# Graph network on one core: edges sorted by source on VectorE inside the weighted sum, no scatter stage, and an attention that gathers its rows

## What was changed

The order by source no longer comes from ranks. At the start of the weighted sum every edge becomes one 32-bit code (source bin, destination, place in the bin), read as a float; with padding there are 2^19 codes, 4096 in each of the 128 partitions. A bitonic sort runs on VectorE between the groups of the weighted sum: 78 compare passes (a minimum and a maximum over 128x2048 each) within the partitions in turns 0 to 5 (a turn is 16 groups), then seven merges of 1 to 7 far passes and 12 near ones. Between far and near passes the codes go through DRAM to swap partitions and columns, 14 times, queued by ScalarE. Then the codes are spelt into the table of edge ends. VectorE and TensorE also count the cells of the later tile stage during the weighted sum. `push_rows` is gone; the first update stores the 40-element node rows to DRAM, and the attention loads the ends of a group and gathers 512 rows by four indirect transfers of GpSimd. TensorE reads the node terms directly, without GpSimd's copies.

```diff
+SLOT_BITS = 12
+WIDTH = 1 << SLOT_BITS
+RUN_BITS = 5
+ORDERED = P * WIDTH
+LOCAL_BITS = P.bit_length() - 1
+NODE_BITS = 14
+BIN_AT = LOCAL_BITS + NODE_BITS
+MARK = 1 << 28
+NO_EDGE = MARK | (P - 1) << BIN_AT
...
-        vector, tensor, scalar = first_update_parts(nc, k, ctx)
+        vector, tensor, scalar, far_ready = first_update_parts(nc, k, ctx)
+        far_stored = k.sem("far_stored")
         block = ctx.enter_context(nc.Block())
+
+        @block.sync
+        def _(sp):
+            sp.wait_ge(far_ready, 1)
+            whole, last = node_rows(k.far_dram)
+            sp.dma_start(whole, k.far_rows[:, 0:BINS - 1, :]).then_inc(far_stored, 16)
+            sp.dma_start(last, k.far_rows[0:LAST, BINS - 1, :]).then_inc(far_stored, 16)
+            sp.wait_ge(far_stored, 32)
...
+FIRST_PASSES = [(merge, bit) for merge in range(1, SLOT_BITS + 1) for bit in range(merge - 1, -1, -1)]
+PASSES_A_TURN = 13
+SWAPPING = MOVING
+MERGES = range(SLOT_BITS + 1, ORDERED.bit_length())
+SWAPS = 2 * len(MERGES)
+SPELLING = SWAPPING + 2 * SWAPS
+SPELT = 1024
+SPELLS = WIDTH // SPELT
...
-            sp.dma_start(k.place_i[:], k.src_dram.rearrange("(p t) -> p t", p=P)).then_inc(src_loaded, 16)
+            sp.dma_start(k.place_i[:], k.in_src.rearrange("(p t) -> p t", p=P)).then_inc(src_loaded, 16)
+            sp.dma_start(codes[0][:, 0:COLS].bitcast(I32), k.in_dst.rearrange("(p t) -> p t", p=P)).then_inc(dst_loaded, 16)
...
+            own_bits = [c[:, 0:COLS].bitcast(I32) for c in codes]
+            order.step(dve.tensor_scalar(own_bits[1], k.place_i[:], LOCAL_BITS, BIN_AT,
+                                         ALU.logical_shift_right, ALU.logical_shift_left))
+            order.step(dve.tensor_scalar(own_bits[0], own_bits[0], LOCAL_BITS, None, ALU.logical_shift_left))
+            order.wait()
+            order.step(dve.tensor_tensor(own_bits[0], own_bits[0], own_bits[1], ALU.bitwise_or))
+            order.wait()
+            order.step(dve.tensor_scalar(own_bits[1], k.place_i[:], P - 1, MARK, ALU.bitwise_and, ALU.bitwise_or))
+            order.wait()
             cut_bins(dve, sort, k, q)
             dve.sem_inc(bins_ready, 1)
+            order.step(dve.tensor_tensor(own_bits[0], own_bits[0], own_bits[1], ALU.bitwise_or))
+            order.step(dve.memset(codes[0][:, COLS:WIDTH], unpack("<f", pack("<I", NO_EDGE))[0]))
...
+            def compare(bit, source, target):
+
+                pairs, out = (c[:].rearrange("p (a c b) -> p a c b", c=2, b=1 << bit) for c in (source, target))
+                order.wait()
+                order.step(dve.tensor_tensor(out[:, :, 0, :], pairs[:, :, 0, :], pairs[:, :, 1, :], ALU.min))
+                order.step(dve.tensor_tensor(out[:, :, 1, :], pairs[:, :, 0, :], pairs[:, :, 1, :], ALU.max))
+
+            def quarters(tile, bit):
+
+                return tile[:].rearrange("p (a c d b) -> p a c d b", c=2, d=2, b=1 << (bit - 1))
+
+            def turn_half(bit, tile):
+
+                half = tile[:].rearrange("p (a c b) -> p a c b", c=2, b=1 << bit)[:, :, 1, :]
+                order.wait()
+                order.step(dve.tensor_scalar(half, half, -1.0, None, ALU.mult))
+
+            def turn_quarters(bit, source, target):
+
+                order.wait()
+                for c in range(2):
+                    order.step(dve.tensor_scalar(quarters(target, bit)[:, :, c, 1 - c, :],
+                                                 quarters(source, bit)[:, :, c, 1 - c, :], -1.0, None, ALU.mult))
+                    if source is not target:
+                        order.step(dve.tensor_copy(quarters(target, bit)[:, :, c, c, :],
+                                                   quarters(source, bit)[:, :, c, c, :]))
+
+            def first_pass(n):
+
+                merge, bit = FIRST_PASSES[n]
+                source, target = codes[n % 2], codes[(n + 1) % 2]
+                if bit == merge - 1:
+                    if merge == 1:
+                        turn_half(1, source)
+                    elif merge < SLOT_BITS:
+                        turn_quarters(merge, source, source)
+                    else:
+                        turn_half(SLOT_BITS - 1, source)
+                        order.wait()
+                        order.step(dve.tensor_scalar(source[:], source[:], row_sign[:, 0:1], None, ALU.mult))
+                compare(bit, source, target)
+
+            def far_pass(merge, n):
+
+                top, odd = merge - SLOT_BITS + RUN_BITS, (merge - SLOT_BITS) % 2
+                source, target = codes[(n + odd) % 2], codes[(n + 1 + odd) % 2]
+                if n == 0 and merge < MERGES[-1]:
+                    turn_quarters(top, codes[1], codes[odd])
+                elif n == 0:
+                    turn_half(top - 1, codes[1])
+                compare(top - 1 - n, source, target)
+
+            def near_pass(n):
+
+                compare(SLOT_BITS - 1 - n, codes[(n + 1) % 2], codes[n % 2])
+
+            def order_codes(i, s):
+
+                if s == 0:
+                    order.wait()
+                    order.restart()
+                if i < RANKING and i * PASSES_A_TURN + s < len(FIRST_PASSES) and s < PASSES_A_TURN:
+                    first_pass(i * PASSES_A_TURN + s)
+                    if i * PASSES_A_TURN + s == len(FIRST_PASSES) - 1:
+                        order.wait()
+                        dve.sem_inc(stretch_ordered, 1)
+                n = (i - SWAPPING) // 2
+                if i <= SWAPPING or (i - SWAPPING) % 2 == 0 or n >= SWAPS:
+                    return
+                merge = MERGES[n // 2]
+                count = SLOT_BITS if n % 2 else merge - SLOT_BITS
+                if s == 0:
+                    dve.wait_ge(codes_swapped, 16 * PER * (n + 1))
+                if s < count:
+                    if n % 2:
+                        near_pass(s)
+                    else:
+                        far_pass(merge, s)
+                elif s == count and n + 1 < SWAPS:
+                    order.wait()
+                    if n % 2:
+                        order.step(dve.tensor_copy(codes[0][:], codes[1][:]))
+                        order.wait()
+                    dve.sem_inc(stretch_ordered, 1)
+
+            def spell(c):
+
+                cut = slice(c * SPELT, (c + 1) * SPELT)
+                code = codes[1][:, cut].bitcast(I32)
+                ends = spelt_ends(c)
+                order.wait()
+                order.step(dve.tensor_scalar(spelt[:], code, BIN_AT - LOCAL_BITS, (P - 1) << LOCAL_BITS,
+                                             ALU.logical_shift_right, ALU.bitwise_and))
+                if c >= 2:
+                    dve.wait_ge(ends_stored, 16 * (c - 1))
+                order.step(dve.tensor_scalar(ends[:, :, 0], code, P - 1, None, ALU.bitwise_and))
+                order.step(dve.tensor_scalar(ends[:, :, 1], code, LOCAL_BITS, (1 << NODE_BITS) - 1,
+                                             ALU.logical_shift_right, ALU.bitwise_and))
+                order.wait()
+                order.step(dve.tensor_tensor(ends[:, :, 0], ends[:, :, 0], spelt[:], ALU.bitwise_or))
+                order.wait()
+                dve.sem_inc(ends_spelt, 1)
+
+            def list_bins(i, n=RING):
+
+                cell.restart()
+                far_off, out = listed_bin[:, 0, 0:n * PER], listed_bin[:, 1, 0:n * PER]
+                local = k.local[:, bass.ds(i * (RING * PER), n * PER)]
+                cell.step(dve.scalar_tensor_tensor(far_off, local, P - 1.0, local, ALU.subtract, ALU.mult))
+                cell.wait()
+                cell.step(dve.tensor_scalar(out, far_off, 0.5, float(2 * P), ALU.is_gt, ALU.mult))
+                cell.wait()
+                cell.step(dve.tensor_tensor(out, out, src_bin[:, 0:n * PER], ALU.add))
+                cell.wait()
+
+            def mark_bins(i, s, again):
+
+                b = s % SLOTS
+                if again or s >= SLOTS:
+                    dve.wait_ge(bins_counted[b], i * (RING // SLOTS) + s // SLOTS)
+                dve.tensor_tensor(bin_hot[b][:], spread(iota[:, 0:BINS], 1, PER),
+                                  spread(listed_bin[:, 1, s * PER:(s + 1) * PER], 2, BINS), ALU.is_equal
+                                  ).then_inc(bins_marked[b], 1)
...
+                own_steps.step(dve.tensor_scalar(src_bin[:, s * PER:(s + 1) * PER], rows[s][:, :, 0].bitcast(I32),
+                                                 LOCAL_BITS, None, ALU.logical_shift_right))
...
+            def one_turn(i, again, n=RING, ordered=False):
+
+                if again:
+                    list_bins(i - 1)
                 for s in range(n):
                     select(i, s, again)
-                dve.sem_inc(local_kept, 1)
-
-            one_turn(0, False)
-            with loop(dve, 1, RANKING) as i:
-                one_turn(i, True)
+                    if again:
+                        mark_bins(i - 1, s, not ordered or i > 1)
+                    if ordered:
```

(157 more changed lines are left out.)

306 lines of the change are left out of this document (53 added, 253 removed).

## What the kernel has to compute

```python
def L0(x, src, dst, norm, W, b):                 # weighted sum, by dst
    return relu(segment_sum(norm[:, None] * x[src], dst) @ W + b)

def L1(h, src, dst, w, fc_w, fc_b, bias):        # attention of 4 heads, grouped by src
    hp = einsum("nf,hfo->hno", h, w)
    e = leaky_relu(a_src[:, src] + a_dst[:, dst] + fc_b, 0.2)
    att = softmax of e over the edges of one src
    return mean over heads of segment_sum(att * hp[:, dst], src) + bias

def L2(x, src, dst):                             # two hops with self loops, by dst
    x = relu(x); norm = dinv[src] * dinv[dst]
    for _ in range(2): x = segment_sum(x[src] * norm, dst)
    return x

def L3(x, weight, attr, src, dst, ...):          # radial convolution with spherical harmonics, by dst
    ...

x = ln(x + L0(x)); x = ln(x + L1(x)); x = ln(x + L2(x)); x = ln(x + L3(x))
```

## Where the time went without the edit

| what | before |
|---|---|
| median of 3 runs | 19509.19 us (19505.7 to 19516.58) |
| profiled execution, its span | 19526.1 us |
| busy share PE, DVE, ACT, POOL | 75%, 69%, 46%, 55% |
| indirect gathers of the weighted sum | 3232, busy 3054.4 us |
| indirect writes of the scatter stage | 3232, busy 3130.0 us |
| indirect gathers of the convolution | 3232, busy 3066.7 us |
| mean DMA rate over the span | 56 GB/s |

### Its profile

One profiled execution on the slowest core, in us unless ns is written; L12 is line 12 of the kernel. 1 busy time (PEld: TensorE's weight loads), 2 busy tenths in 40 slices (PEclk: granted clock), 3 DMA queues, 4 the chain that ended last, 5 costly groups with the idle time before them and its releaser, 6 DMA issues. The chain is left out here.

```text
span 19526.1 us, 384224 instructions
## 1 busy us (share of the span) xinstructions
PE 14639.1 (75%) x90401; PEld 11856.7 (61%) x90403; DVE 13477.5 (69%) x32521; ACT 8968.3 (46%) x19931; POOL 10723.9 (55%) x11492
## 2 busy tenths in 40 slices
PE   1333333338888888879986888888878888888887
PEld 1333333336666666659884555555568888888887
DVE  5111111116555555558887999899989999999999
ACT  5622222221000000039984888788855555555554
POOL 4677777775777777752211000000038888888887
PEclk9999999998777777779997999999989999999998
DMA  2222222232222222225543333233322222222223
GB/s 67 16 18 17 17 17 17 17 16 61 68 68 68 67 68 68 68 51 50 50 42 79 105 105 105 91 105 105 106 61 45 45 45 45 45 45 45 45 45 41
DMA packets 2474856, 1092.66 MB, mean 56 GB/s; under 512 B 1948758, under 2 KB 2168119, under 8 KB 2473529
## 3 DMA queue, kind: packets, MB, share of 16 engines
q1 hardware_dynamic: 1812392, 640.07, 16.0%
q0 software_dynamic: 312576, 231.97, 7.9%
q10 hardware_dynamic: 349748, 219.11, 4.8%
HBM read 997.70 MB, written 96.88 MB: 56 GB/s over the span
## 5 line engine op out<-in xcount | busy, mean ns | idle before, releaser
L2838 POOL DMA_INDIRECT conv_far<-conv_rows x3232 | 3066.7, 949 | 2859.4 <-DMA tile_ends<-ends_by_src,window_of_tile 2008.3
L1567 POOL DMA_INDIRECT rows_by_src<-push_row,push_index x3232 | 3130.0, 968 | 1006.4 <-issue 982.2
L818 POOL DMA_INDIRECT weighted_far<-in_x_dram,weighted_rows x3232 | 3054.4, 945 | 1109.9 <-issue 978.5
L896 PE MATMUL weighted_total<-weighted_message,weighted_hot 128*128 128x33 f32 x6464 | 1542.0, 404 | 2589.2 <-ACT weighted_message L940 2550.2
L1420 PE MATMUL hop_sums_ps<-hop_hots,place_i 128*96 128x512 bf16 x11904 | 2827.9, 381 | 387.5 <-issue 382.1
L896 PEld LDWEIGHTS weighted_total<-weighted_message,weighted_hot 128*128 128x128 f32 x6464 | 1438.3, 328 | 2693.7 <-issue 2693.5
L2959 PE MATMUL conv_radial_a<-radial,conv_hidden 128*128 128x256 f32 x6464 | 2666.2, 498 | 376.7 <-DVE conv_products_b L3097 300.0
L1346 DVE TENSOR_SCALAR hop_hots<-hop_wide_iota,hop_nodes 128x512 bf16<-128x512 f16 x10416 | 2842.2, 335 | 1.9 <-PE hop_sums_ps L1420 1.9
L851 DVE TENSOR_TENSOR weighted_hot<-weighted_extra,local_of_edge 128x512 f32<-128x512 f32 x808 | 558.9, 692 | 2886.7 <-PE weighted_total L896 2850.5
L1420 PEld LDWEIGHTS hop_sums_ps<-hop_hots,place_i 128*96 128x96 bf16 x11904 | 1347.1, 123 | 1383.7 <-issue 474.9
L2959 PEld LDWEIGHTS conv_radial_a<-radial,conv_hidden 128*128 128x128 f32 x6464 | 1804.1, 327 | 438.9 <-issue 428.2
(11 more groups left out here) (363 smaller groups left out, 27920.6 us busy)
## 6 DMA issues: line engine op xcount, KB each, us to landing
hop_line<-sources_of_tiles SPq DMA_DIRECT2D x744, 512.0 KB
push_line<-local_by_group ACTq DMA_DIRECT2D x808, 256.0 KB, 3.4
conv_weights<-weight_by_group SPq DMA_DIRECT2D x808, 128.0 KB
att_far_all<-rows_by_src SPq DMA_DIRECT2D x880, 80.0 KB
weighted_far<-in_x_dram,weighted_rows POOLq DMA_INDIRECT x3232, 2.4
rows_by_src<-push_row,push_index POOLq DMA_INDIRECT x3232, 2.2
conv_rows<-edges_by_dst SPq DMA_DIRECT2D x3232, 4.0 KB
conv_far<-conv_rows POOLq DMA_INDIRECT x3232
```

Of the source, the lines that this page charges most:

```text
L818: pool.indirect_dma_start(far[s][:, j, :], None, table, bass.IndirectOffsetOnAxis(ap=rows[s][:, j, 0:1].bitcast(I32), axis=0)).then_inc(ga ...
L896: last = pe.matmul(total[:].rearrange("p n c -> p (n c)")[:, bass.ds(at[s % SLOTS * HALVES + j // COLUMNS], width)], hot[b][:, j, :], mess ...
L1567: pool.indirect_dma_start(k.rows_by_src, bass.IndirectOffsetOnAxis(ap=index[s][:, j:j + 1], axis=0), row[s][:, j, :], None).then_inc(writt ...
L2838: pool.indirect_dma_start(far[s][:, j, :], None, k.conv_dram, bass.IndirectOffsetOnAxis(ap=rows[s][:, j, 0:1].bitcast(I32), axis=0)).then_ ...
```

## Timing with the edit

The kernel now needs 2.2% less time.

| what | before | after |
|---|---|---|
| median, us | 19512.89 (4 runs, 19505.7 to 19517.83) | 19089.76 (4 runs, 19085.67 to 19097.45) |
| ratio after/before | 1 | 0.9784, 95% interval 0.977 to 0.9798 |
| profiled execution, its span, us | 19526.1 | 19083.9 |

The change takes 423 us off, where 1089 us had been forecast; the measured time lies 450 us above the top of the range.

The account below looks back on a forecast made before the run. The prediction took GpSimd handing out indirect transfers to set the pace. From 19509 us it took 4150 for the scatter stage, added 2925 for the attention and 135 for the weighted sum and loading/storing: about 18420 us, range 18320 to 18640 us.

Parts of the forecast that it names:

- the scatter stage goes whole: Scatter stage, before the attention: removed from 4497 us to 8646 us, about -4150 us, all on the path.
- the attention becomes bound by GpSimd: Attention: 3520 added transfers take 4400 to 4506 us, other engines' 1533 us hide under them; it grows by about 2925 us.
- nearly all fits under the gathers: Weighted sum: VectorE's sort, 850 us of compares plus perhaps 650 us of other work, hides almost wholly under GpSimd's gathers.
- strongest way to the other side: Weighted sum: compares stall gathers, swaps starve row loads, 850 and 500 us replacing 100; about 19680 us; chance of slower 0.05.
- beside a half-busy VectorE: Scatter stage: its gathers, 968 ns each while VectorE is half busy, show nothing of the feared stall.
- all 850 us of the compares: Weighted sum, unfavourable case: gathers stand still while VectorE's compares stream through SBUF, adding about 850 us.
- 500 us for the swaps: Weighted sum, unfavourable case: the sort's swaps through memory starve the row loads, adding about 500 us.
- 1.25 to 1.28 us a gather: Attention: time per indirect transfer, issue included, giving 4400 to 4506 us for 3520 transfers.
- 100 us for VectorE's crowded turns and the swaps: Weighted sum: allowance for turns of some 94 us against 90 us, and 14 transposes disturbing row loads; 100 us.

## Looking back

### Why the prediction was right and where it failed

The forecast was 18420 us, at most 18640; the kernel took 19089.76 us.

**Right: the change is faster, and the scatter stage goes whole.** For that stage the forecast was -4150 us; the traces show it from 4497.3 to 8645.9 us, 4149 us, and the stages behind the attention took as long as before (9340 against 9347 us).

**Right in kind: the attention becomes bound by GpSimd.** In the change it hands out 3520 gathers at 0.944 us and 0.303 us of issue (1066.7 us over 3520), 1.25 us apart where nothing holds them up. That alone would be about 4390 us, where the prediction had taken 4400 to 4506. VectorE, TensorE and ScalarE, which needed 1533 us before, are less than half busy there (1204, 2132 and 1321 of 4300 us).

**Wrong, and the main cause of the missing gain: that the sort's work on VectorE "nearly all fits under the gathers" of the weighted sum.** The prediction counted VectorE's time and found room for it. There is room. But a gather of GpSimd that begins while VectorE works on two operands from SBUF does not run beside it: it ends 0.82 us after that operation does. Each of the sort's 380 compares of 2.28 us held up one gather, 423 us in all beyond the 0.944 us that a gather takes otherwise. With what other wide operations held up, the same 3232 gathers were busy for 3507 us in place of 3054. The weighted sum ended 403 us later. With the second operand of the 380 compares in PSUM, at the same count and length of operations, the gathers took 954 ns in place of 1085 and the last one began at 4393 us, against 4786 us in the change and 4383 us before it. The sort's own work thus costs 11 us where it holds up nothing. Leaving out the swaps of codes through DRAM changed nothing in the gathers (1087 ns), so their traffic is not the cause.

This is the mechanism that the prediction had named as its strongest way to the other side (GpSimd's gathers stand still while VectorE's compares stream through SBUF) and then put aside, because the gathers of the scatter stage ran at 968 ns beside a half-busy VectorE. That evidence was misread. VectorE's wide operations there had one operand in PSUM, as the trace of the kernel before shows (`push_rank` and `push_fixed` are PSUM tensors):

```profile
8203.28 0.57 DVE L1609 TENSOR_TENSOR push_bin_hot<-push_fixed,push_src_bin 128x396 bf16<-128x396 f32 x1
8203.76 0.68 DVE L1622 TENSOR_TENSOR push_turned<-push_line,push_fixed 128x512 f32<-128x512 f32 x1
...
8204.53 0.56 DVE L1626 TENSOR_TENSOR push_ranked<-push_rank,push_bin_hot 128x396 f32<-128x396 f32 x1
```

The transfer that began during the second of these was not held, and neither was any of the 729 that began during this operation in the whole stage (at most 0.98 us):

```profile
8203.93 0.97 POOL L1567 DMA_INDIRECT rows_by_src<-push_row,push_index  x1 [0.30 <-issue]
```

The step that failed is the reading of "beside a half-busy VectorE" without asking where its operands lie. The prediction's price for the stall, all 850 us of the compares, was too high in turn: only a gather that begins during a compare waits, for what is left of it, and the compares cost 423 us. Its 500 us for the swaps did not show at all. (With 850 and 500 us in place of 100 its sum gives 19670 us, not the 19680 that it states.)

The Trainium skill's page SBUF — State Buffer, section "Who interferes with whom", says that a VectorE instruction with two SBUF inputs contends with a GpSimd instruction that reads SBUF, and one with at most one SBUF input outside the two-port modes does not. By that rule the traces agree on both sides: 1085 against 954 ns for the same gathers, with only the second operand moved. The gathers here read their row numbers from SBUF.

**Wrong for the same reason: the attention's pace.** The prediction's 1.25 to 1.28 us a gather left out VectorE's product of rows and shares, 1.26 us on two SBUF operands, once in eight gathers. Of its 440 executions 359 held up a gather, mostly from 0.94 to 1.9 us, and the gathers of the stage were busy 325 us longer than 3520 of 0.944 us. With only the shares moved to PSUM the attention's gathers took 950 ns in place of 1036, 305 us less in all, and the kernel 18787.69 us, a ratio of 0.9644 to the kernel before in place of 0.9784.

**Not foreseen: the padded groups.** Some 70 groups at the end of the 880 (from about 9355 us on) are padding and all gather one row, node 0's. These gathers landed after 32 us in place of 2.4 us and cost some 60 us of waits for the ends of the next groups and a tail of some 30 us. With padding that names different rows the kernel took 19026.84 us against 19089.76 us, beside kernels before of 19509.52 and 19512.89 us.

**Over-counted: the rest of the weighted sum.** The prediction had set aside 100 us for VectorE's crowded turns and the swaps. Without the second SBUF operand the stage took about 11 us more than before, so this term, for what it was meant for, was about 90 us too large.

Together: with compares and product relieved of their second SBUF operand, and padded groups that meet real edges (the codes left unsorted, the count and size of the operations the same), the kernel took 18314.32 us. That is 775 us under the change and 106 us under the forecast of 18420 us. So the forecast sum described a kernel without these costs. The second SBUF operands cost about 390 us in the weighted sum and 300 us in the attention, the one padded row up to 90 us more; the miss was 670 us and not 775, because the forecast was 106 us too high in its other terms, the 100 us above all.

### What to carry to other kernels

Before work is moved to VectorE "under" a stage that GpSimd's indirect transfers set the pace of, look where the operands lie. Here, with both in SBUF, each transfer that began meanwhile was held until the operation had ended, however idle VectorE was on average. Moving one operand to PSUM removed that at no cost in VectorE's own time (2279 against 2285 ns for 128x2048), and it was worth 300 us in the attention by two small edits. In the sort it was shown only with codes left unsorted: a true compare has both of its operands in SBUF, so that there the 390 us are a price and not yet a saving. And when padding becomes the list of a gather, give it different rows; that was worth 60 us.

### What the runs showed of the hardware that was not expected

- A gather that began during a two-operand SBUF operation ended 0.82 to 0.83 us after it in the sort, and 0.81 us after it in the attention, nearly its own 0.94 us again. VectorE was not slowed: the compares took 2285 ns, and 2279 with one operand in PSUM.
- Two operands in SBUF are not the only case. In the kernel that took 18314.32 us a copy of 128x4096, from one tensor in SBUF to another, held a gather as well, until 0.82 us after its end (first two lines). In the kernel after, two reductions of 2.78 us left the gathers that began meanwhile at 0.94 us (last two lines show one). What sets such operations apart was not tested.

```profile
1765.76 2.48 DVE L965 COPY codes<-codes 128x4096 f32<-128x4096 f32 x1
1766.42 2.63 POOL L843 DMA_INDIRECT weighted_far<-in_x_dram,weighted_rows  x1 [0.30 <-issue]
...
1140.88 2.78 DVE L472 TENSOR_REDUCE src_bin_of<-src_passed 128x26 f32<-128x2522 f32 x1
1141.96 0.94 POOL L843 DMA_INDIRECT weighted_far<-in_x_dram,weighted_rows  x1 [0.31 <-issue]
```

- 128 rows gathered from one address of DRAM: the DMA share of the queue was 88.9% where it is 10.3% with padding that names different rows, the rate over the stretch was 13 in place of 16 GB/s, and the landing came after 32 in place of 2.4 us. GpSimd's own instruction stayed at 0.94 us, so its busy time doesn't show it; the waits for later plain loads do.
- TensorE's granted clock from 1400 to 3800 us, in the weighted sum, was 1.00 (2.4 GHz) in the profile of the change and in that with the shares in PSUM, and 0.50 (1.2 GHz) in those without the swaps and with counted padding. The last gather of the stage began at 4785.6, 4795.1, 4791.6 and 4791.4 us. So with GpSimd as the limit, TensorE's clock made no difference that stands out from these 10 us. Why it differs between these profiles is not shown.
